# A six-layer decoder on eight cores: a new order of the steps on every engine's queue

**Profiler page.** How to read it: one execution, slowest core, us unless ns; L and a number is a source line. 1 busy time by engine, 2 the same in 40 slices (tenths; PEclk the granted TensorE clock), 3 DMA queues, 4 the chain that set the end, 5 groups by cost and what they waited for, 6 DMA issues and landing times.

```text
span 1015.5 us, 18308 instructions; the slowest of 8 cores (1002.7 to 1015.5 us)
## 1 busy us (share of the span) xinstructions
PE 807.2 (79%) x6870; PEld 487.2 (48%) x6870; DVE 772.5 (76%) x1975; ACT 596.3 (59%) x1350; POOL 228.2 (22%) x265
## 2 busy tenths in 40 slices
PE   0799999999788997788899866556868763899985
PEld 0555465555455554464466533223645331565553
DVE  4579777567867888798666888997588998867674
ACT  1454575676856667627464666466447667456653
POOL 1000011122100221282132320100270710285302
PEclk9889899999999898799999987786968775999998
DMA  3823000211100000210010000000200000100001
GB/s 55 192 86 115 2 22 1 82 34 52 39 1 2 1 33 1 85 43 10 20 47 23 10 28 6 4 27 21 81 7 6 2 13 1 38 25 25 2 1 42
DMA packets 24592, 32.57 MB, mean 32 GB/s; under 512 B 7974, under 2 KB 12830, under 8 KB 24120
## 3 DMA queue, kind: packets, MB, share of 16 engines
q1 hardware_dynamic: 24504, 31.40, 11.0%
HBM read 22.35 MB, written 9.05 MB: 31 GB/s over the span
## 4 chain that ended last, share of the span: by engine, by line
PE 49%; DVE 23%; ACT 20%; issue 3%; POOL 0%; DMA 0%; DVEq 0%; POOLq 0%; ACTq 0%
PE pj L1229 9%; PE pj L1262 9%; ACT pr L1501 9%; PE pj L1292 8%; DVE mp L1694 7%; PE pj L1218 6%; PE pj L1369 3%; PE pj L1270 2%; PE pj L1239 2%; DVE found L980 2%; DVE cost L921 2%; PE pj L1344 2%; DVE turn L989 2%; PE pj L1405 2%; PE pj L1356 1%
## 5 line engine op out<-in xcount | busy, mean ns | idle before, releaser
L1694 DVE TENSOR_REDUCE mp<-pj 128x2 f32<-128x512 f32 (+1 forms) x448 | 265.4, 652 | 38.0 <-PE pj L1344 35.3
L1501 ACT ACTIVATE pr<-pj 128x512 f32<-128x512 f32 (+1 forms) x448 | 230.1, 608 | 81.6 <-PE pj L1270 79.9
L1292 PE MATMUL pj<-pr,v 128*32 128x256 f32 (+1 forms) x1792 | 129.6, 434 | 11.6 <-ACT pr L1501 11.2
L1292 PEld LDWEIGHTS pj<-pr,v 128*32 128x32 f32 (+1 forms) x1792 | 57.3, 121 | 64.7 <-issue 21.6
L1603 POOL TENSOR_TENSOR Dnrm<-Dnrm,power 128x32 f32<-128x32 f32 x8 | 43.5, 5436 | 59.1 <-DVE Dnrm L1670 59.1
L1262 PE MATMUL pj<-Dq,Dk 32*128 32x512 f32 x256 | 51.6, 717 | 2.4 <-DVE mp L1694 1.0
L1262 PE MATMUL pj<-Cq,Ck 32*128 32x512 f32 x256 | 51.2, 693 | 2.2 <-ACT pr L1501 2.2
L1262 PE MATMUL pj<-Aq,Ak 32*128 32x512 f32 x256 | 49.6, 659 | 0.7 <-ACT pr L1501 0.5
L1635 POOL TENSOR_TENSOR Arstd<-Ave,power 128x2 f32<-128x2 f32 x8 | 5.6, 703 | 188.7 <-DVE Ave L1767 188.7
L921 DVE TENSOR_TENSOR_SCAN cost<-kept,cost,raw 128x64 f32<-128x64 f32 x96 | 39.4, 410 | 8.6 <-ACT cost L873 5.1
L1635 POOL TENSOR_TENSOR Brstd<-Bve,power 128x2 f32<-128x2 f32 x16 | 11.2, 702 | 151.9 <-DVE Bve L1767 151.9
(11 more groups left out here) (306 smaller groups left out, 1986.1 us busy)
## 6 DMA issues: line engine op xcount, KB each, us to landing
Ax0T<-in_xT SPq DMA_DIRECT2D x8, 256.0 KB, 5.7
Ax<-in_x SPq DMA_DIRECT2D x8, 256.0 KB, 4.8
x_A_scratch<-Ax SPq DMA_DIRECT2D x8, 256.0 KB, 2.3
Bx<-x_A_scratch SPq DMA_DIRECT2D x8, 256.0 KB, 3.2
x_B_scratch<-Bx SPq DMA_DIRECT2D x8, 256.0 KB, 2.0
Cx<-x_B_scratch SPq DMA_DIRECT2D x8, 256.0 KB, 2.6
x_C_scratch<-Cqr SPq DMA_DIRECT2D x8, 256.0 KB, 2.0
Dx<-x_C_scratch SPq DMA_DIRECT2D x8, 256.0 KB
```

The source lines that it names most:

```text
L1292: ins = pe.matmul(ck.bank(step)[r:r + VW, at:at + S], vv[s][0:n, i, h, :], probs, start=(i == 0), stop=(i == len(tiles_) - 1), skip_group_ ...
L1501: ck.tell(act.activation(dst, ck.bank(scored + (bank,))[0:n, :], ACT.Exp, scale=HD ** -0.5), "probs_ready", step)
L1694: ins = dve.tensor_reduce(dst, src, AX.X, ALU.max, negate=True)
```

**Starting point.**

| What | Before |
| --- | --- |
| median of 3 runs | 1016.49 us |
| profiled execution | 1017.38 us, span of the slowest core 1015.5 us |
| spans of the eight cores | 1002.7 to 1015.5 us |
| TensorE matmul busy (PE) | 807.2 us, 79% |
| VectorE busy (DVE) | 772.5 us, 76% |
| ScalarE busy (ACT) | 596.3 us, 59% |
| GpSimd busy (POOL) | 228.2 us, 22% |
| DMA moved | 32.57 MB, mean 32 GB/s |
| chain that ended last | PE 49%, DVE 23%, ACT 20%, issue 3% |

**Computes.**

```python
x = _layernorm(x + _L0_attn_ref(x, Wq, Wk, Wv))                  # self-attention, 16 heads of 16
x = _layernorm(x + _L0_xattn_ref(x, ctx, ctx, wq, bq, ...))      # cross-attention over 77 tokens
x = _layernorm(x + _L0_ffn_ref(x, w_gate, w_up, w_down))         # gated MLP with ternary weights, 8-bit activations
x = _layernorm(x + _L1_attn_ref(x, qkv_w, qkv_b, proj_w, proj_b))  # self-attention with rotary positions
x = _layernorm(x + _L1_xattn_ref(ctx, x))                        # dynamic time warping, below
x = _layernorm(x + _L1_ffn_ref(x, Wq, bq, ...))                  # attention with a gate per token
...
def _align_one(small, large):                # 77 x 256 and 256 x 256, one batch
    D = _pairwise_euclidean(small, large)
    R = _dtw_cost(D)                         # R[i,j] = D[i,j] + min(R[i-1,j], R[i,j-1], R[i-1,j-1])
    i_idx, j_idx, valid = _backtrack(R, T_small, T_large)
    contrib = small[i_idx] * valid[:, None]
    return jnp.zeros((T_large, d)).at[j_idx].add(contrib)
```

**Modification.** The five strings of TURNS are replaced; nothing else changes. Each string has the same marks as before in another order, so each engine does the same steps, and the steps of one chain keep their order. The order was made anew by the procedure that made the one before, with three durations in it taken from a trace. Most differences are exchanges among neighbours. On the sync queue (sp) the first T (the loads of phase D's weights) moves ahead of the first store of phase B, and the second T (the store of the warp's edge row) moves behind the last store of B and the load of l. On VectorE (dve) the first step of Z moves behind three more steps of o and p. Cut to the rows that show this (sp and pool whole):

```diff
         "pe": (
-            "110y110000023000000000000000011z10100442444411211113112111111333332221113452533533332233352222224232222X2332332244443455"
...
+            "110y11020000030000000000000001110z10044244441121111312111111313333242123115523533333232335222222243222X22333232244443455"
...
         "dve": (
-            "YpYYYYYYYYYYYYYYYYYYYYYYYYYYYYYYYYpYYmYYnYYYYpYYYpYpYYpYYopooorpprZrppoqqqpsrrqqtsstZZZZtZZZZZZqZZqZqqZsZqZZZZZZqZqZqZqr"
...
+            "YYpYYYYYYYYYYYYYYYYYYYYYYYYYYYYYYpYYnYmYYYYYpYYpYYpYYYpYYpoooorpprppoZqqqprsqqstrstZZZZtZZZZZZZZqqZZqqZZsqZZZZZqZqZqZqZ"
...
         "pool": (
-            "031245b6a7adbcaecdebfdhcgfghefgiThjkkilijlmmjnnklooppmnorpqqstrsqtqsrrtusuvuwvtwwvxxuwvxx"
+            "0143256ba7cabdacedbfecgdfghhefgiThjijkklimmjkllnoonppmnorpqqtsrstsqqtrrusuvwvtwvxuxwwxvux"
         ),
         "sp": (
-            "1y02031z4X4375206764251a5b36c7edhagfdbceifjTgkThlminjipojkklYYYmYlYYYYnYnmYrooqpsptZZZZZZZZZqZurvswtxwuvx"
+            "1y00233z4X175540264a615b267c37dheTagfbdceifjgkhlTmionjikpjlkYYYmYlYYYnYYonYmrpqosptZZZZZZZZZqZurvswtxwvux"
         ),
```

More of the change, by code:

```diff
@@ L268 @@
         "pe": (
-            "110y110000023000000000000000011z10100442444411211113112111111333332221113452533533332233352222224232222X2332332244443455"
-            "54337764746454646467446767745555556555664466656666555566675665577776aaa7776a77777677ababbaaaab7baa7abaa7bbbabaaccabbbacb"
-            "bcbddccbbaaabcdbadccaabdcbcbabaecbbeecccedcedcceddcebcbfffdfddcfdccddcdcceedddefedeccgggedgeeddfeeeddedffffegfdffgfdfhef"
-            "fhegegghfghgfghhgggheefgffhhgghhghhghhhfhhffgggehheefghhhgghfihhggihijhjijkiikkkjillijkllkiiiiiiljiijliiijiijijiijijjjij"
@@ new lines @@
+            "45337767446454646467446764775555565555664466656666555566675665577776aaa7776a77777677ababbaaaaba7ab7abaa7bbbabaaccabbbacb"
+            "bcbddccbbadaabbadcccaabbdccbababeecbceccedcedccedcbdecbffffdddcdfccddcdcceeddeefddeccgggdegeddefeeeddedffffefdfgfgfdfhef"
+            "fhgeegghfghgfhghgggeehfgffghhghhghhghhfhfhfgehgghhegefhhhghfgihghgiihhjijijkkkikjillikjklliiiiiililjijiiijiijjiiijijjjij"
+            "jjjjljjlikjijmkjmjmjkmkkkkkmmkkjlkkkkkjllkllnkknklkllnnklllllkmolmllollomolmmmmlmnnmpmnmponppommommnnnmnmnnmnppmnnnpnnnm"
@@ L277 @@
+            "nnooooooomnnnoooopooonnmopppppppoppoppppooppprpoporrpqprqqsqrtqqtqqssqqqqqqssqrtqrqtrqqqqrrrrrqqrtrrqsrstqsrrqqrrrrrrrss"
+            "sssssstsssssrtssstusttstttsuuttutttttvututwvtvvwutvutwuuutvwwuuuuuuvuuuuvxwuvvvuuvvvxvuvwvxvvvvxuwvxwuwwvwwwwwxvwwwxwwvx"
+            "wxvwwxxwvwxxxxxxxxxxwxxxxxx"
         ),
         "act": (
-            "110023000000000044211113111111553333223222222233233444437766444444555556666655556656677677aaa77777bbaab7aaababaccbbbcbda"
-            "aadbaadaaccbbababbbcebeccecbcbddfffcccdddccdcceedcecggdgddeeedddedffddffffheeeghfghgegegefffghhghhhhfffgfggheeefgfghhhgh"
@@ L281 @@
[L281 to L284, removed]
+            "110023000000000044211113111111553333223222222233233444437766444444555556666655556656677776aaa77777bbaab7aaabababccbbcdba"
@@ new lines @@
+            "aadbaadcaabcbababbebbecccecbcdbdfffcccdddccdcceedcceggdgddeeedddedffddffffeheeghfgheggeegffgfhhghhhhffffgggheefegfghhhgh"
+            "hggihghhhjkiilkkjiiiiljliiiiiijjijjjjjjjiijmjkkkkmmjkjkkkkllknllklkklllllolllmmmmnnpYmoommmYmYYnYYmYnnnYYYYYYYYppYYmYYnY"
+            "YnYnYYnYYYnYYYYnYYYYYYYoYYYoooYYmmnYYYoooonYYnYYYYYYYYoYYYYYYYYYYYYoYYYYYYYYYYYpYYpYYYpYYpYYYYYpppoppppoorppZqrrqqZZZZqZ"
+            "rqZZtZsZZZZZZqqqqZZsZssZZZrZZttZqZqqZZqZZqZZrZZrqrrrZZZZtZZZstZqZZZZZqrrrrrZZZZrZZZZZZZZZZZZZZZZZZZZZZZZZsZZZZsZZZZZZrsZ"
@@ L285 @@
+            "ZZZsZZsssssssttsttuuutttttutvuvvwtvtuuvwwwuuuuuuuwuvvvvxuvvvvvxuxxvwwwwwxwwwwvwvwxxxxxwxxxxxxx"
         ),
         "dve": (
-            "yy11y000000y00000z111zz001044442111121z33333222X1321415333352222243XXX2224555433344754666766777565554466566467555a777767"
-            "6aaab6aab7abb77baacbbaaadccbbaaabbcabaadcbbbcaabbcebddecceeccbbcfdddfcccccddceddefdeccgdddfeedddfefegfgeddffhgeeeggffhhg"
-            "fheeffgghhehggfghffhfgghhgheeghhhfggfhhhggiihhiijTjkkkkijiljiiliYlliiiijijjjjiijjjjijillllkkijjmkkmjjkmmkkkkkljkknllkkll"
@@ L290 @@
-            "nlnnkmmllmmllooomolmmmmnnmnnppppoYYoYnYYYYYYYYYYYYmYYYnYYnmYnnYYYYYnYpYYYYYYpYYYYmYnYYYoYYoYmYYoYYnYYYYoYYYoYYnYnooYoYYp"
-            "YpYYYYYYYYYYYYYYYYYYYYYYYYYYYYYYYYpYYmYYnYYYYpYYYpYpYYpYYopooorpprZrppoqqqpsrrqqtsstZZZZtZZZZZZqZZqZqqZsZqZZZZZZqZqZqZqr"
-            "ZtZrZqZrZZrZZZZrZtZZsZZZZqrZrrrZqZZZZZrZssZZZZsZZZZqZsqZqZqZrZrZZZZZZZZZZZZZrZsZZZZZZZZZZZZZZZZZZZZZZZZZZZZZsZZZZZssstst"
-            "rurttssturuststssututtvvvwwwtvtvuuuutuwtttwuuuuuvvxvxvvxuuvvvvwvwxuuxwwwuvwwwwwvuxxxxvxwwvvwxxxxxvwwwxxxxxx"
+            "yy11y000000y00000z111zz010044442111121z3333342232X11215333352222234XXX2224555433344754666766777556554465666467555a777767"
@@ new lines @@
+            "6aaab6aab7abb77baabbcaaadccbbaaabbcabaabdccbbaabbecbddecceeccbbfcdddfcccccddcefddedcecgdddfeedddfefefggeddffgheeeggffhhg"
+            "fheeffgghhehggfgfhfhfgghhgheeghhhggffhhhggiihihjiTjkkkkijiljiiliYlliiiijijjjjiijjjjijillllkkijjmkkmjkjmmkkkkkljkknllklkl"
+            "nlnnkmmmllmlloomoolmmmmnmnnnppppoYoYnYYYYYYYYYYYYYYYYnYmYmnnYnYYYnYYYpYYYYpYYYYYYYmYYYnoYoYYoYmYYYYYYYnYoYoYYYYnonoYoYYp"
+            "YYpYYYYYYYYYYYYYYYYYYYYYYYYYYYYYYpYYnYmYYYYYpYYpYYpYYYpYYpoooorpprrppoZqqqprsqqstrstZZZZtZZZZZZZZqqZZqqZZsqZZZZZqZqZqZqZ"
@@ L294 @@
+            "ZtZqZrZZrrrZZtZZZrZZsZZZZqrZrrZrZZZZqZrZZssZZZsZZZZqZsqZqqZZrZrZZZZZZZZZrZZZZZZZZZZZZZsZZZZZZZZZZZZZZZZsZZZZZZZZZZssstst"
+            "rurttssturuststssututtvvvwwwtvvtuuuutuwtttwuuuuuvvxvxvvxuuvvvvvwwxxuwwuwuvwwwwvwuxxxxxvwwvvwxxxxxwvwxxwxxxx"
         ),
         "pool": (
-            "031245b6a7adbcaecdebfdhcgfghefgiThjkkilijlmmjnnklooppmnorpqqstrsqtqsrrtusuvuwvtwwvxxuwvxx"
+            "0143256ba7cabdacedbfecgdfghhefgiThjijkklimmjkllnoonppmnorpqqtsrstsqqtrrusuvwvtwvxuxwwxvux"
```

**After the run.** Run time went up by 1.1%.

| What | Before | After |
| --- | --- | --- |
| median of all runs (22 each) | 1026.47 us | 1028.78 us |
| ratio of the compared runs, 95% interval | 1 | 1.0109 [1.0081, 1.0138] |
| profiled execution | 1017.38 us | 1031.74 us |
| spans of the eight cores | 1002.7 to 1015.5 us | 1004.0 to 1029.9 us |
| PE, DVE, ACT, POOL busy on the slowest core | 807.2, 772.5, 596.3, 228.2 us | 815.6, 778.1, 597.6, 229.6 us |

The new order is 1.1% slower by the ratio.

The account below looks back on a forecast made before the run. It took TensorE (475 to 600, 860 to 1000 us) and VectorE (600 to 700, 750 to 860 us) as limiting, with 46 us idle. A tenth back, 4 us, gave 1016.5 - 4 = 1012 us, range 999 to 1030.

Parts of the forecast that it names:

- The work of each engine stays, and only the idle time of the engine that limits a stretch can change: Whole kernel: no instruction is added, removed or resized, so only the limiting engine's idle time can change; no size given.
- What the order could win is a tenth, 4 us, of the 46 us in which the limiting engines idle from 475 us on: 475 to 700 and 750 to 1000 us: idle time 12.4 + 12.9 + 10.5 + 10.6 = 46 us, a tenth won, 4 us.
- the sum's only term: The limiting engines' 46 us of idle time, 475 to 700 and 750 to 1000 us, of which 4 us was expected back.
- The wait for the first input stays: Start of the kernel: TensorE's 29.4 us wait stays, since that load is still the first transfer on its queue.
- TensorE's other waits are exchanged for others: Waits for ScalarE (29.7 us, 33 pieces) and VectorE's maxima (17.1 us, 13): a new order exchanges them as easily as removes them.
- The move on the sync queue is worth about nothing: Sync queue, from 425 us: heavy weights earlier, edge store later; neighbouring transfers waited for results, not the queue; about nothing.
- The strongest way to a slower time is the second warp's later start, 12 us, 1028 us: 700 to 750 us: three more VectorE steps precede that start; with the two VectorE stretches 12 us lost, kernel 1028 us.
- That the time would stay within 2%: Whole kernel: time within 2% of before, chance 0.83; faster by over 2% 0.09, slower by over 2% 0.08.
- the side, 4 us faster: Whole kernel: the new order was expected to be faster, 1016.5 - 4 = 1012 us.

**Why the prediction was wrong.**

**The main cause.** The new order of GpSimd's queue in phase B (cross-attention and MLP, from about 220 to 435 us) is what makes the kernel slower. The whole change measured 1.0082 [1.0052, 1.0113] when it was run again; the whole change with only that one string's phase-B part put back measured 0.9998 [0.9972, 1.0023]. The slowest core at full clock went from 1022.1 to 1013.1 us, 9 us, where the kernel before had 1013.2 and 1013.0 us beside them. GpSimd is busy for only 22% of the span and does the same 1.27 us additions in both orders. By the traces it costs because of when it does them: the new order lets two bias additions for later batches, which nobody waits for yet, fall on VectorE steps that stand in its queue on the way to the MLP's input. Part of the loss is in phase B itself, on all cores, and part behind it, on three cores.

**What the traces show of the way.** In the kernel after, on all eight cores, a VectorE step of 0.16 us takes 1.27 us and ends with GpSimd's addition, 61 us behind the end of phase A, and a second, in another step, adds 1.1 us 32 us later. With GpSimd's phase-B order put back both are gone and the first step takes 0.16 us again. (A third of the same length, 118 to 125 us behind phase A, is in every kernel, the one before included, and sets none apart.) With GpSimd's order alone new, both are there and the kernel takes 1.0044 [1.0023, 1.0065] of its time. The delay of 1.1 us falls on a chain that TensorE waits for, and TensorE's mean granted clock in the 13.5 us around it is 0.87 instead of 1.00. Against the kernel with GpSimd's order put back, the inputs of the eight MLPs come level for the first two, 1.1 us late behind the first collision, 3.7 us late behind the second and no later after that; all of phase B takes 213.1 us instead of 208.7 us (middle of the eight cores, second run of the whole change). TensorE's waits for VectorE in phase B are 7.6 us instead of 4.9 us, while VectorE's waits for GpSimd's results are 4.4 us in both, so late results of GpSimd are not the source. Against the kernel before, the granted clock over the whole of phase B is no lower (0.95 and 0.94 on core 5), and the phase's loss is idle time of TensorE. The Trainium skill, "SBUF — State Buffer", section "Who interferes with whom", says that VectorE in a two-port mode, which tensor_scalar can enter, contends with GpSimd: "Whoever issues first gets the shared pair for the whole instruction; the other **fully blocks** (not throttle)." The trace agrees for the first collision: the step that grew from 0.16 to 1.27 us is a tensor_scalar, GpSimd had begun 0.02 us before it, and both ended within 0.02 us of each other. In the second the tensor_scalar of VectorE starts 0.04 us ahead of the addition in the record and is still the one that grew, so the recorded starts do not tell who was first. That the collisions are the way by which the order costs rests on these traces; an order that differs in one addition alone was not run.

**A second loss behind phase B.** On three of eight cores the stretch from the end of phase B to the first row of the warp took 153.1 to 153.4 us instead of 147.6 to 148.0 us, in both traces of the whole change. The same number of matmuls was busy 6.4 us longer there, at a mean granted clock of 0.94 instead of 0.99: three cores spent 17 us of the stretch at 1.2 GHz, the others 3 to 7 us. The Trainium skill, "TensorE: Matmul & The Clock Gate", section "What's actually happening", says that the array's clock is gated to half when the array has had little to do. The trace shows the half clock but not this reason for it. On core 1 the clock fell at 468.6 us; from 460.5 us up to there 63 recorded matmul starts match those of core 5 from 450.5 us on, to within 0.01 us, and core 5 kept 2.4 GHz. So no wait of TensorE in those 8 us set the two cores apart. With the new order behind phase B alone no core took the longer form (147.4 to 149.1 us), nor with phase B's alone (147.0 to 148.6 us); in the traces it came only with both new, and it was gone when GpSimd's order in phase B was put back (147.6 to 149.3 us). As the slowest core sets the time, and among the cores at full clock it was one of the three in both profiles of the whole change, the 5.5 us of the longer form are part of the 9 us. What tips a core into it was not found.

**Step by step.**

- The work of each engine stays, and only the idle time of the engine that limits a stretch can change: this step failed. The lists of instructions stayed, their times didn't: a small VectorE step grew from 0.16 to 1.27 us under a GpSimd addition, and on three cores TensorE took 6.4 us more for the same matmuls at a lower granted clock.
- What the order could win is a tenth, 4 us, of the 46 us in which the limiting engines idle from 475 us on: the sum's only term was about the right size for what it looked at, though no row stood behind the tenth: the new order behind phase B alone measured 0.9973 [0.9954, 0.9992], 2.7 us, and the idle time of the limiting engines there fell from 46 to 44.8 us between the two cores compared. But the sum began at 475 us and held a gain alone. The stretch from 220 to 435 us, where the steps of eight batches change places on all five queues, was put at nothing without a reason; phase B's new order alone, with all cores at full clock, cost 5 us, a ratio of 1.005. And inside the sum's first stretch, 475 to 600 us, most of the second loss came as longer matmuls at a lower clock, which a sum of idle time does not hold.
- The wait for the first input stays: it held, 29.4 us before, 29.3 us after on the cores compared.
- TensorE's other waits are exchanged for others: this held. The two largest even fell, from 29.7 to 26.3 us and from 17.1 to 13.9 us, on the cores compared, and one of 11.5 us came new, near 600 us on all cores; the new order behind phase B alone has it too and was no slower. A list of the largest waits over the whole span did not show the loss, which lies in a few waits of 1 to 2 us and in the clock behind them.
- The move on the sync queue is worth about nothing: neither transfer was moved by itself. Both moves are in phase B's new order without GpSimd's, which measured 1.0046 [1.0009, 1.0082], or 1.003 with all cores at full clock, so their worth stays open within that.
- The strongest way to a slower time is the second warp's later start, 12 us, 1028 us: that its time is near the one measured is luck. The second warp's first row came 150.9 to 154.3 us behind the first warp's before and 150.1 to 151.5 us after, so no later; from the first row of the warp to the end the cores took 425.2 to 431.4 us before and 423.5 to 430.2 us after, and the part of the order that moves that start was a gain.
- That the time would stay within 2% held, and the range of 999 to 1030 us too; the side, 4 us faster, did not. The kernel is 1.1% slower by the ratio, 0.8% in the second run.

**How the parts add up.** The new order of phase A alone measured 0.9992, that of phase B alone 1.0108, that behind phase B alone 0.9973. Their product is 1.0072, near the 1.0082 [1.0052, 1.0113] of the whole, but only because half of phase B's executions held a pair of cores at a granted clock of 0.87 to 0.88. With the 1.005 of the other half the product is 1.0015, some 7 us short: the parts do not add up, because the longer form behind phase B, 5.5 us on three cores, came only with both new. With GpSimd's part out of phase B, and all cores at full clock, 0.9992 × 1.003 × 0.9973 = 0.9995, against 0.9998 [0.9972, 1.0023]. The intervals are 0.2 to 0.4% each way, so differences of a few microseconds between parts are not settled.

**What stays open.** The rest of phase B's new order, without GpSimd's, measured 1.0046 [1.0009, 1.0082], 1.003 with all cores at full clock. Its trace holds one collision of the same kind, a step of 1.24 instead of 0.21 us under an addition that GpSimd makes at its old place in the string; that is hardly the reason, as the kernel before has one of 1.25 instead of 0.22 us under the same addition. No order with a single addition moved was run, and what lowers TensorE's clock on three cores of eight behind phase B is not known.

**What to carry to other kernels.**

When a new order of queues is judged, lay the two timelines side by side for every engine that shares a port with another, also for one that is busy for only a fifth of the time: here additions that nobody waited for yet were moved on top of small steps, and 9 us of 1013 hung on the string that did it. Look for collisions in the old timeline too, so that one which both orders have is not counted against the new one. Count no stretch out: cut the span at marks that every core passes (the last store of each phase) and budget each part, before any one of them is read closely. And take instruction times as fixed only while the neighbours on the other engines stay; a procedure that orders steps by fixed durations doesn't see this, so the collision has to be looked for in a trace of the new order. Before parts are added up, see that their executions had the same granted clocks.

**What the runs showed of the hardware.**

A VectorE tensor_scalar of 128x2 f32 waited out a whole GpSimd addition of 128x512 f32: 0.16 us became 1.27 us. A scalar_tensor_tensor of the same size did so too, 0.22 us became 1.25 us. The small steps at the end of phase B in the kernel before were held in the same way by GpSimd's memsets (1.49 us) without a loss that shows.

One and the same program took one of two set times in a stretch, by core: about 147.7 or 153.3 us from the end of phase B to the warp, with no core between in either trace of the whole change. The difference was in the granted clock (0.99 and 0.94 over the stretch) with 1151 and 1152 matmuls. TensorE's clock fell to 1.2 GHz on one core and stayed at 2.4 GHz on another behind 8 us in which their 63 recorded matmul starts matched to within 0.01 us.
